# A GIN pass with a new order of work on ScalarE and VectorE, and one subtraction on another engine

## What was changed

In the GIN pass ScalarE's order within a step goes from h1, h2, h0, attributes, bias, messages to messages, attributes, bias, h0, h1, h2. VectorE's goes from h0, raw, select, h1, h0 low part, statistics, message low part to select, message low part, h0, raw, attribute low part, h0 low part, h1, statistics. `attr_lo` moves from GpSimd to VectorE. `select_matrices` reads its places from a small tile copied once a group, and the statistics go to a small tile that is copied out once a group, so that the instructions in the steps have fixed addresses. Two semaphores of the early stages are shared.

```diff
-def select_matrices(nc, c, pair, select):
+def select_matrices(nc, c, pair, select, near):
...
-                                       c["place"][:, bass.ds(pair.quad, 1), pair.odd + b], None, ALU.is_equal)
+                                       near[:, pair.quad_slot, pair.odd + b:pair.odd + b + 1], None, ALU.is_equal)
...
             def _(pool):
-                def split_attr(q):
...
-                    nc.gpsimd.tensor_tensor(attr_lo[:, q % 2, 0:columns], attr[:, q % GROUP, 0:columns],
...
-                gather_quads(nc, pool, c, dram["x"], gathered, rows_added, 2, table_steps, split_attr)
-                for q in range(2 * NQ - 4, NP):
-                    split_attr(q)
+                gather_quads(nc, pool, c, dram["x"], gathered, rows_added, 2, table_steps)
...
             def _(act):
                 def step(at):
+                    if pair := at(5):
+                        act.wait_ge(rows_added, pair.done())
+                        nc.scalar.activation(msg_hi[:, half, blocks], raw[:, b, 0:pair.new], ACT.Relu).then_inc(msg_rounded, 1)
+                    if pair := at(2):
...
+                        nc.scalar.copy(attr_hi[:, b, 0:pair.new * P], attr[:, pair.place, 0:pair.new * P]).then_inc(attr_rounded, 1)
+                    if pair := at(2):
+                        if pair.has(2):
+                            act.wait_ge(rows_added, pair.before(2))
+                        nc.scalar.copy(edge_ps[:, b, 0:pair.new], c["b_edge"][:].rearrange("p (o d) -> p o d", o=1)
+                                       .broadcast_to([P, pair.new, D])).then_inc(biased, 1)
+                    if pair := at(8):
...
+                        nc.scalar.copy(h0t_hi[:, b], h0[:, b]).then_inc(h0_rounded, 1)
                     if pair := at(10):
...
             def _(dve):
                 def step(at):
+                    if pair := at(5):
+                        if pair.has(2):
+                            dve.wait_ge(agg_done, pair.before(2))
+                        if pair.place == 0:
+                            if pair.has(1):
+                                dve.wait_ge(select_done, pair.before(1))
+                            dve.wait_ge(table_steps, (pair.group + 1) * TABLE_STEPS)
+                            nc.vector.tensor_copy(near[:], c["place"][:, bass.ds(pair.group * GROUP_QUADS, GROUP_QUADS), :])\
+                                .then_inc(near_ready, 1)
+                            dve.wait_ge(near_ready, pair.group + 1)
+                        select_matrices(nc, c, pair, select[:, b], near).then_inc(select_done, 1)
+                    if pair := at(5):
+                        dve.wait_ge(msg_rounded, pair.done())
+                        nc.vector.scalar_tensor_tensor(out=msg_lo[:, half, blocks], in0=raw[:, b, 0:pair.new],
...
                     if pair := at(7):
...
                     if pair := at(4):
...
+                    if pair := at(2):
+                        dve.wait_ge(attr_rounded, pair.done())
+                        if pair.has(2):
+                            dve.wait_ge(edge_done, pair.before(2))
+                        nc.vector.tensor_tensor(attr_lo[:, b, 0:pair.new * P], attr[:, pair.place, 0:pair.new * P],
...
+                    if pair := at(8):
+                        dve.wait_ge(h0_rounded, pair.done())
...
                     if pair := at(10):
...
                     if pair := at(13):
...
+                        if pair.place == 0 and pair.has(GROUP):
+                            dve.wait_ge(stats_moved, pair.group)
                         for h in range(2):
-                            last = nc.vector.bn_stats(c["bn_stats"][:, h, bass.ds(pair.q, 1), :],
+                            last = nc.vector.bn_stats(stats[:, h, pair.place:pair.place + 1, :],
...
+                        if pair.place == GROUP - 1 or pair.last():
+                            pairs = pair.place + 1
+                            dve.wait_ge(stats_done, pair.done())
+                            nc.vector.tensor_copy(c["bn_stats"][:, :, bass.ds(pair.group * GROUP, pairs), :],
+                                                  stats[:, :, 0:pairs, :]).then_inc(stats_moved, 1)
```

More of the change, by code:

```diff
@@ L69 @@
 SPLIT = ("w_edge", "w1", "w2", "g1", "g2", "g3")
+WEIGHTS_LANDED = 16 * (6 + 8)
+CONSTANT_STEPS = len(SPLIT) + 10
 class Pair:
@@ L166, in constants @@
         m = Memory(nc, stack)
-        weights_in = m.sem("weights_in")
+        weights_in = c["weights_in"]
         pool_done = c["pool_done"]
-        dve_done = m.sem("const_dve_done")
+        dve_done = c["early_steps"]
         iota_i = m.sb("iota_i", [P, QUAD], I32)
@@ L196, in _ @@
                         load(c[name][:, h:h + 1], dram[name][h * P:(h + 1) * P].rearrange("(p o) -> p o", o=1))
-                sp.wait_ge(weights_in, 16 * (6 + 8))
+                sp.wait_ge(weights_in, WEIGHTS_LANDED)
             @block.scalar
@@ L245, in _ @@
                 nc.vector.tensor_copy(c["iota32"][:], iota_i[:])
-                dve.wait_ge(weights_in, 16 * (6 + 8))
+                dve.wait_ge(weights_in, WEIGHTS_LANDED)
                 for name in SPLIT:
@@ L309, in search @@
         pool_done = c["pool_done"]
-        chain = m.sem("search_chain")
-        looked = m.sem("search_looked")
+        chain, first_step = c["early_steps"], CONSTANT_STEPS
+        looked, first_look = c["weights_in"], WEIGHTS_LANDED
         with nc.Block() as block:
@@ L347, in _ @@
                 nc.vector.tensor_copy(rows[:, 0:COLS + 1], dst_i[:, 0:COLS + 1]).then_inc(chain, 1)
-                dve.wait_ge(chain, 3)
+                dve.wait_ge(chain, first_step + 3)
                 nc.vector.tensor_scalar(upto[:], limit[:], rows[:, COLS:COLS + 1], None, ALU.is_le).then_inc(chain, 1)
-                dve.wait_ge(chain, 4)
+                dve.wait_ge(chain, first_step + 4)
                 nc.vector.scalar_tensor_tensor(out=chosen[:], in0=limit[:], scalar=rows[:, 0:1], in1=upto[:],
@@ L353, in _ @@
                 nc.vector.tensor_tensor(falls[:], rows[:, 0:COLS], rows[:, 1:COLS + 1], ALU.is_gt).then_inc(chain, 1)
-                dve.wait_ge(chain, 6)
+                dve.wait_ge(chain, first_step + 6)
                 nc.vector.tensor_reduce(broken[:, 7:8], falls[:], AX.X, ALU.add).then_inc(chain, 1)
-                dve.wait_ge(looked, LIMITS)
+                dve.wait_ge(looked, first_look + LIMITS)
                 nc.vector.tensor_tensor(less[0:NQ], found[0:NQ, :, 0:COLS],
@@ L359, in _ @@
                                         .broadcast_to([NQ, LIMITS, COLS]), ALU.is_lt).then_inc(chain, 1)
-                dve.wait_ge(chain, 8)
+                dve.wait_ge(chain, first_step + 8)
                 nc.vector.tensor_reduce(count[0:NQ], less[0:NQ], AX.X, ALU.add).then_inc(chain, 1)
-                dve.wait_ge(chain, 9)
+                dve.wait_ge(chain, first_step + 9)
                 nc.vector.tensor_tensor(partly[0:NQ], count[0:NQ], found[0:NQ, :, COLS + 2], ALU.mult)\
                     .then_inc(chain, 1)
-                dve.wait_ge(chain, 10)
+                dve.wait_ge(chain, first_step + 10)
                 nc.vector.tensor_tensor(before[0:NQ], partly[0:NQ], found[0:NQ, :, COLS + 1], ALU.add)\
                     .then_inc(chain, 1)
-                dve.wait_ge(chain, 11)
+                dve.wait_ge(chain, first_step + 11)
                 nc.vector.tensor_scalar(rel[0:NQ], before[0:NQ, 1:LIMITS], before[0:NQ, 0:1], None, ALU.subtract)\
                     .then_inc(chain, 1)
-                dve.wait_ge(chain, 12)
+                dve.wait_ge(chain, first_step + 12)
                 nc.vector.tensor_tensor(broken[0:NQ, 0:2], rel[0:NQ, 0:2], bound[0:NQ, 0:2], ALU.is_gt)
@@ L375, in _ @@
                     .then_inc(chain, 1)
-                dve.wait_ge(chain, 13)
+                dve.wait_ge(chain, first_step + 13)
                 nc.vector.tensor_reduce(nbroken[:], broken[:], AX.X, ALU.add).then_inc(chain, 1)
-                dve.wait_ge(looked, LIMITS + 1)
+                dve.wait_ge(looked, first_look + LIMITS + 1)
                 nc.vector.tensor_scalar(c["starts"][0:1, 0:NQ], start_row, 0.0, float(E), ALU.max, ALU.min)
-                dve.wait_ge(looked, LIMITS + 2)
+                dve.wait_ge(looked, first_look + LIMITS + 2)
                 nc.vector.tensor_scalar(c["fast"][:], broken_sum, 0.0, None, ALU.is_equal).then_inc(chain, 1)
-                dve.wait_ge(chain, 15)
+                dve.wait_ge(chain, first_step + 15)
                 nc.vector.tensor_copy(c["fast_i"][:], c["fast"][:])
@@ L389, in _ @@
             def _(pe):
-                pe.wait_ge(chain, 5)
+                pe.wait_ge(chain, first_step + 5)
                 for t, eighth in enumerate(EIGHTHS):
@@ L394, in _ @@
                                      rows[:], start=True, stop=True).then_inc(looked, 1)
-                pe.wait_ge(chain, 11)
+                pe.wait_ge(chain, first_step + 11)
```

(67 more changed lines are left out.)

## What the kernel has to compute

```python
e = edge_attr @ W_edge + b_edge
msg = relu(x[src] + e)
agg = segment_sum(msg, dst, num_segments=N)
h = (1.0 + eps) * x + agg
h = relu(h @ W1 + b1) @ W2 + b2
mean, var = h.mean(axis=0), h.var(axis=0)     # statistics are taken in the pass
```

## Baseline

| | |
|---|---|
| time, median of 3 | 4812.88 us (4812.66 to 4822.52) |
| profiled execution: time, span | 4807.59 us, 4805.8 us |
| GIN pass in the span | about 80 to 1360 us |
| 400 to 800 us, busy: PE, DVE, ACT, POOL | 351, 333, 270, 222 us of 400, PE clock 0.96 |
| `h1t_lo`, DVE, 128x512, mean of one | 686 ns; idle before it 79.3 us in 160 |
| `h1t`, ACT, 128x256, two per pair | 480 ns each |
| `attr_lo`, POOL | 1028 ns; idle before it 364.5 us in 161 |
| `msg_lo`, DVE: 128x512, 128x768 | 1266 ns, 972 ns |

### One profiled run, no edit

How to read it: one execution, slowest core, us unless ns; L and a number is a source line. 1 busy time by engine, 2 the same in 40 slices (tenths; PEclk the granted TensorE clock), 3 DMA queues, 4 the chain that set the end, 5 groups by cost and what they waited for, 6 DMA issues and landing times. The chain is left out here.

```text
span 4805.8 us, 91900 instructions
## 1 busy us (share of the span) xinstructions
PE 3693.6 (77%) x25918; PEld 3459.0 (72%) x25918; DVE 2930.9 (61%) x8173; ACT 2977.8 (62%) x6203; POOL 2482.9 (52%) x2663
## 2 busy tenths in 40 slices
PE   4888888888954444878788777788877868888887
PEld 3888888888844343777777767777777757878777
DVE  5888888888967774444444434444444446666666
ACT  2666666666757874555555554555555637877778
POOL 4555555555536564544455435455444355555552
PEclk8999999999965555888888887888888979999998
DMA  4544545445449995555555544555555457777776
GB/s 105 149 143 144 150 140 148 144 142 146 139 165 339 338 342 193 169 158 157 157 158 157 157 145 152 157 158 157 157 156 156 149 174 222 233 225 230 224 220 193
DMA packets 729629, 858.88 MB, mean 179 GB/s; under 512 B 136335, under 2 KB 616234, under 8 KB 729520
## 3 DMA queue, kind: packets, MB, share of 16 engines
q1 hardware_dynamic: 632218, 652.14, 42.6%
q0 software_dynamic: 94080, 205.08, 15.1%
q10 hardware_dynamic: 3222, 0.43, 0.1%
HBM read 639.00 MB, written 257.52 MB: 187 GB/s over the span
## 5 line engine op out<-in xcount | busy, mean ns | idle before, releaser
L1449 DVE TENSOR_TENSOR gcn_agg_lo<-gcn_agg_ps,gcn_agg_hi 128x1024 fp32r<-128x1024 f32 x196 | 240.1, 1225 | 1081.9 <-ACT gcn_agg_hi L1481 1021.8
L488 POOL DMA_INDIRECT rows<-ga_scratch,node_i x490 | 492.6, 1005 | 504.6 <-DVE gcn_rows_lo L1458 329.8
L488 POOL DMA_INDIRECT rows<-x_scratch,node_i x490 | 492.4, 1005 | 498.4 <-DVE gcn_rows_lo L1458 323.1
L1481 ACT CAST gcn_agg_hi<-gcn_agg_ps 128x1024 fp32r<-128x1024 f32 x196 | 197.9, 1010 | 886.1 <-remote 851.5
L488 POOL DMA_INDIRECT rows<-gb_scratch,node_i x490 | 492.9, 1006 | 446.1 <-DVE fin_rows_lo L1638 261.4
L520 PE MATMUL gcn_agg_ps<-gcn_select,gcn_rows_hi 128*128 128x256 f32 (+2 forms) x1960 | 587.8, 325 | 24.8 <-DVE gcn_rows_lo L1458 18.6
L534 PE MATMUL gcn_h_ps<-g_hi,gcn_agg_hi 128*128 128x256 f32 x1568 | 476.2, 304 | 167.5 <-ACT gcn_h_ps L1473 92.4
L488 POOL DMA_INDIRECT rows<-x_in,node_i x490 | 513.2, 1047 | 163.4 <-issue 126.6
L520 PE MATMUL gcn_agg_ps<-gcn_select,gcn_rows_lo 128*128 128x256 f32 (+2 forms) x1960 | 559.4, 318 | 3.7 <-issue 3.6
L534 PE MATMUL gcn_h_ps<-g_lo,gcn_agg_hi 128*128 128x256 f32 x1568 | 469.6, 300 | 78.7 <-issue 76.1
L534 PE MATMUL gcn_h_ps<-g_hi,gcn_agg_lo 128*128 128x256 f32 x1568 | 467.3, 298 | 65.2 <-issue 62.7
(11 more groups left out here) (197 smaller groups left out, 12593.2 us busy)
## 6 DMA issues: line engine op xcount, KB each, us to landing
own<-x_t_in SPq DMA_DIRECT2D x196, 256.0 KB
h_scratch<-h2t SPq DMA_DIRECT2D x196, 256.0 KB
h2t_in<-h_scratch SPq DMA_DIRECT2D x98, 512.0 KB, 5.5
x_sb<-x_in SPq DMA_DIRECT2D x98, 512.0 KB, 7.0
x_scratch<-x SPq DMA_DIRECT2D x98, 512.0 KB, 5.7
gcn_own<-x_scratch SPq DMA_DIRECT2D x98, 512.0 KB
ga_scratch<-gcn_h SPq DMA_DIRECT2D x98, 512.0 KB
gcn_own<-ga_scratch SPq DMA_DIRECT2D x98, 512.0 KB
```

The lines of the kernel that those rows point to most:

```text
L488: pool.indirect_dma_start(out=c["rows"][0:n, slot, b], out_offset=None, in_=source[:, :], in_offset=bass.IndirectOffsetOnAxis(ap=c["node"] ...
L1449: nc.vector.tensor_tensor(agg_lo[:, b], agg_ps[:, b], agg_hi[:, b].bitcast(F32), ALU.subtract)\
L1481: nc.scalar.copy(agg_hi[:, b], agg_ps[:, b]).then_inc(agg_rounded, 1)
```

## Timing with the edit

The edit cost 3.4% of the run time.

The kernel after takes 4971.85 us in the median of 9 runs (4954.39 to 4983.05), the kernel before 4810.48 us in the median of 10 (4796.91 to 4822.52): 1.0338 times as long, 95% interval 1.0319 to 1.0358. The profiled execution took 4982.98 us, its span is 4981.1 us.

The account below looks back on a forecast made before the run. A closed chain of ScalarE and VectorE waits bounds the GIN pass: 8.1 us busy, minus 0.8 overlap, minus 0.3 msg_lo, plus 0.3 group work, gives 7.3 to 7.4 per pair, adding 157 us: 4,970 us, range 4,900 to 5,070.

Parts of the forecast that it names:

- That the ring closes and sets the pace: GIN pass: the new order closes a chain of ScalarE and VectorE waits through every step, bounding each pair; slower 0.89.
- The length of the ring: GIN pass: one turn of the closed wait chain takes 7.3 to 7.4 us per pair, 0.8 above before.
- The 157 us foretold for the pass: GIN pass: 0.8 us more per pair, times 196 pairs, lengthens the pass by 157 us.
- The busy times of the ring: ScalarE and VectorE instructions in the GIN wait chain: 8.1 us per pair, minus 0.3 for msg_lo no longer held up.
- The overlaps: GIN wait chain: neighbours on one engine overlap by about 0.1 us, eight times, taking 0.8 us off per pair.
- The work of new groups: GIN pass: the table of each eight pairs, 1.6 us, and the new copies add about 0.3 us per pair.
- The subtraction on VectorE lies in a wait: GIN pass, VectorE: the attribute subtraction, about 0.4 us, fits in its wait for h0t_hi.
- GpSimd was what held `msg_lo` up: GIN pass, VectorE: removing GpSimd's subtraction probably removes what holds msg_lo up, minus 0.3 us per pair.
- worth nothing by itself: GIN pass, GpSimd: it was idle enough that relieving it of work gains nothing by itself.
- The way to a faster kernel: GIN pass: shorter select, statistics and msg_lo close the chain in about 6.3 us; pass loses 50 us, 4,763 us; faster 0.08.
- TensorE has slack: GIN pass: TensorE, busy 88% before, gets slack and does not set the end.

## Afterwards

### Why the time went up, and where the prediction held

The main cause: the new orders close a ring of waits between ScalarE and VectorE that goes once through every step. VectorE's `raw` of a step releases ScalarE's bias copy; behind the bias copy, in program order, stand `h0t_hi` and the h1 evictions; their end releases VectorE's `h1t_lo`, and behind that stand statistics, the next step's select, `msg_lo`, `h0` and `raw`. One turn is the least time a pair can take: 7.07 us in a turn without the work of a new group, 7.41 us in the mean, against 6.58 us before. The stage grew from 1263.6 to 1416.0 us and the kernel from 4810.48 to 4971.85 us.

- **That the ring closes and sets the pace** was foretold from the order of the code and the waits, and it held. With only the bias copy moved to the end of ScalarE's step, the kernel took 0.9843 of before and the stage 1167.8 us. With only select moved behind `attr_lo`, out of the ring and into one of VectorE's waits, the stage lost 109.1 us and the kernel took 1.0127 of before. With both old orders, and all else of the change kept, the kernel took 0.9847 of before. These three ran on another chip than the kernel after, and the ratios are each to before on its own chip.
- **The length of the ring.** It was forecast at 7.3 to 7.4 us per pair, from busy times less what neighbours on an engine overlap; measured 7.41. The 157 us foretold for the pass stand against 152.4 in the stage and 161.4 in the medians. That it came so close is in part luck, as small errors cancel. The busy times of the ring, with `msg_lo` no longer held up, were put at 7.8 us and add up to 7.7 in the kernel after (select 0.91 instead of 0.96, bias copy 0.70 instead of 0.74, `h0t_hi` 0.61 instead of 0.65). The overlaps were put at 0.8 and take 0.67 in the turn of 7.07 us, and that turn's two hand-overs from engine to engine, 0.07 together, were left out. The work of new groups, put at 0.3, is what is left between that and 7.41.
- **The subtraction on VectorE lies in a wait.** It was put at about 0.4 us and measured 0.48; it fits, since VectorE still waits 0.9 us per pair after it. Put back on GpSimd, with the new orders kept, it made the kernel slower, 1.0461 of before instead of 1.0338: VectorE's wait before `h0t_lo` grew from 0.9 to 1.3 us, and `msg_lo` (949 ns instead of 818) and select (361 instead of 331) were held up.
- **GpSimd was what held `msg_lo` up.** The prediction took 0.3 us off for this, as a guess; it measured 1119 to 818 ns. Without GpSimd's subtraction but with both old orders it took 811 ns, with the subtraction back on GpSimd and the new orders 949. The timeline of before shows how, with GpSimd's subtraction and VectorE's `msg_lo` side by side:

```profile
694.77 1.01 POOL L920 TENSOR_TENSOR attr_lo<-attr,attr_hi 128x384 fp32r<-128x384 f32 x1
...
694.83 1.51 DVE L1114 SCALAR_TENSOR_TENSOR msg_lo<-raw,msg_hi 128x512 fp32r<-128x512 f32 x1 [0.32 <-issue]
```

  GpSimd ends at 695.78 and `msg_lo` at 696.34, 0.56 us later; the same form takes 0.68 to 0.69 us where GpSimd's subtraction is not in its way. From 200 to 1200 us of before, 47 of the 76 `msg_lo` of this form met a subtraction, and each of them ended 0.56 us after it, also the 17 that are recorded as starting ahead of it, by up to 0.28 us. So of its 0.68 to 0.69 us at most 0.13 were done before GpSimd had ended. The Trainium skill, "SBUF — State Buffer", section "🔬 SBUF: two separate sides", has this as an exclusive lock on a port pair that the two engines share, held for a whole instruction, which a VectorE instruction with two SBUF inputs needs against a GpSimd instruction that reads SBUF. The trace agrees: `msg_lo` reads two tiles in SBUF, and in all 47 meetings it waits for the end of GpSimd's instruction. By the same section the one that starts first gets the pair; by the recorded starts that is not so for the 17 that started ahead and waited all the same.
- **The step that fell short** is that taking work off GpSimd is "worth nothing by itself" since GpSimd was idle enough. GpSimd's idle time indeed is worth nothing, but its subtraction cost VectorE's `msg_lo` 0.3 us per pair, and this was counted as a term of the new ring only. With the subtraction on VectorE, fixed addresses and both old orders the kernel took 65.3 us less than before on the same chip, 0.33 us per pair, and `msg_lo` 0.31 us less. The sizes point to `msg_lo`; that the subtraction alone made this gain is not shown, as the fixed addresses came with it in every run.
- **The way to a faster kernel**, fixed addresses and a quieter GpSimd that shorten select, statistics and `msg_lo` until the ring closes in 6.3 us, did not come, though `msg_lo` did become shorter. Fixed addresses shorten neither of the other two: select took 334 ns before and 331 after, the statistics 414 and 415 ns. Whether fixed addresses save anything between instructions was not tried apart from the rest.
- **TensorE has slack**, as foretold: its first matrix product of `h1t_ps` waited 229.8 us in 200 to 1400 us, nearly all of it for ScalarE and VectorE (60.5 us in 200 to 1250 us before), and the granted clock was 0.95 in 200 to 1200 us (0.96 before).

### What to carry to other kernels

In a software pipeline with a fixed order on each engine, a pair cannot take less than the longest closed chain of waits that comes back to itself one step later; write that chain down from the waits and add up the durations before an order is changed, as no engine's busy share shows it. The same stages in another order took this kernel from 0.985 to 1.034 of before, and one stage, the bias copy, put at another place in its engine's step took back all of it. An engine waits while the ring runs through the other engine. Work put into such a wait was nearly free here, and work taken out of the ring and put there shortened the turns: with select moved so, the shortest turn fell from 7.06 to 6.14 us. Taking work out of such a wait gave nothing: with the attribute subtraction off VectorE, its wait only grew.

### What the runs showed of the hardware

- A subtraction of GpSimd stretched VectorE's `msg_lo` (two inputs in SBUF) from 0.69 us to between 1.50 and 1.84 where the two met, though the engines share no semaphore there. GpSimd took 1028 ns in the mean for the subtraction that VectorE did in 482 ns, 2.1 times as long. GpSimd's shortest, 0.73 us for 128x256 and 1.00 for 128x384, are 1.8 times VectorE's means of 0.42 and 0.55. The Trainium skill, "GPSIMD Engine Reference", section "8. Key points", says that VectorE is about twice as fast at elementwise work; the trace agrees, with 1.8 to 2.1.
- Select, a comparison with one tile and a per-partition scalar, was held up by GpSimd as well: with the subtraction back on GpSimd the three selects of one step took 1.27 us (after: 0.80 to 0.81) around a subtraction of 0.75 us, and their mean rose from 331 to 361 ns. From 200 to 1200 us 33 selects took 0.71 to 0.77 us, and each ended 0.08 or 0.15 us after a subtraction. It goes the other way too: the 33 of the 65 subtractions of 128x256 that ran against a wide `msg_lo` of VectorE took about 1.73 us, the other 32 0.73 to 0.76. By what part of select the two engines meet, the runs do not show.

```profile
703.37 1.27 DVE L553 TENSOR_SCALAR gin_select<-iota,place_near 128x256 fp32r<-128x256 f32 x3
...
703.81 0.75 POOL L926 TENSOR_TENSOR attr_lo<-attr,attr_hi 128x256 fp32r<-128x256 f32 x1 [6.77 <-ACT attr_hi L996]
```

- The two chips differ by 2% on the same kernel: the kernel before took 4810.48 us on one and 4714.13 us on the other. The parts of the program outside the GIN stage took 3542 and 3565 us in the traces of the first, 3484 to 3502 in those of the second.
